# Attention scalars as rows in four 32-partition strips of a pair of groups, and the reset gate's recurrent product made early for three of four kept groups

## The chip, the cores and the metric

One core of a Trainium2 chip runs the kernel. The metric is the device time of one execution in microseconds; shorter is better. All arithmetic is float32 except for a small part at the start.

## The reference

The input is a graph of 50,000 nodes with 128 values each and 25,000 directed edges sorted by their target. Two layers follow one another, each inside `x = layernorm(x + layer(x))`, and the normalisation is without weights.

Layer 0 is two graph convolutions with a relu in between: `h = x @ W`, and each node gets the sum over its incoming edges of `h[src] * dinv[src] * dinv[dst]`, plus its own `h * dinv^2`, plus a bias.

Layer 1 is a gated update. With `y` the output of the first normalisation:

```
att = sigmoid(y[src] @ W_att[:128] + y[dst] @ W_att[128:] + b_att)
messages = (y[src] @ W_msg + b_msg) * att
agg = sum of messages by dst
r = sigmoid(agg @ W_ih_r + y @ W_hh_r + biases)
z = sigmoid(agg @ W_ih_z + y @ W_hh_z + biases)
n = tanh(agg @ W_ih_n + bias + r * (y @ W_hh_n + bias))
h = (1 - z) * n + z * y
out = gamma * (h - mean) * rsqrt(var + eps) + beta    (mean and var over all nodes)
```

The two parts of the change are the attention scalars (two numbers per node, `y @ W_att` in its two halves) and `y @ W_hh_r`, the reset gate's recurrent product.

## The kernel before

**Tiling.** The nodes are padded to 98 groups of 512 (`NG`, `GN`), each group being four tiles of 128 nodes (`J`). In SBUF a group is either 128 x 512 with nodes on the partitions (four tiles beside one another) or transposed, with the 128 values on the partitions and the 512 nodes along the row. Groups go in pairs to the DRAM tables. For the last 58 groups (index 40 and up, `KEPT`, `FREE`) the candidate's recurrent product and later `h` stay in SBUF (`keep`); the first 40 groups, the unkept ones, go through the tables HN and HT.

**Passes.** After the set-up the program runs four passes over the groups, and each engine runs its own part of a pass as a software pipeline: `step` is called once per step t, and `group_of(k)` is group t - k. Semaphores order the engines. The passes are: the graph convolutions (165 to 607 us in the profile), the norm pass (from 611 us to about 1000), the GRU pass (to about 1477) and the final normalisation. A pass's neighbours' rows are fetched by POOL with three indirect gathers per group (L916), all of a pass in one sequence; the gathers of the GRU pass read the table MT and start only when every row of MT is stored.

**The norm pass, step by step for a group g.** SP loads the group's own rows (OWN, L775). TensorE aggregates the gathered rows with a one-hot matrix (L1700, 10 passes), VectorE adds the own rows (L1396) and makes the row statistics, ScalarE normalises (L1046) into `n_m`. Four steps after the aggregation TensorE transposes the four tiles (L1718), ScalarE copies them out as `n_T` (L1054): that is `y` with the values on the partitions. Two steps later `products` (L1721) runs on TensorE: the candidate's recurrent product (L1683), for every second group the reset gate's recurrent product too (L1689), and the attention scalars, one product per tile of 128 nodes, with the tile of y as the stationary weights and `watt_sb`, 128 x 2, as the moving operand:

```
for j in range(J):
    last = nc.tensor.matmul(bank[4 + g.slot(2)][:, 2 * j:2 * j + 2], y[:, j * P:(j + 1) * P], watt_sb[:], start=True, stop=True)
```

So the two scalars of each node come out in columns, with the nodes on the partitions. VectorE reads them (L1426, L1427): the target's half into `AD_ALL`, both into the two last columns of the group's rows `n_m`, which SP stores to MT (L783). ScalarE copies the recurrent products out (L1061, L1069), and SP stores the early gates to the table HR (L792). The banks 6 and 7 alternate between the candidate's and the gate's product, and two pages hold the copied gates.

**The GRU pass.** For each group, TensorE aggregates with the attention-weighted one-hot (L1776) and makes the products of the three gates: reset (L1761 recurrent, L1763 from the aggregate), candidate (L1765), update (L1768 recurrent, L1769). Where `gate_early` holds, the recurrent part of the reset gate isn't multiplied: SP loads it from HR (L828), ScalarE copies it into the PSUM bank (L1119) and L1763 adds to it. `gate_early` holds for even groups from 2 to 94, 47 in number. ScalarE makes the sigmoids and the tanh, VectorE the elementwise part.

**Order.** Every engine executes its steps in the order in which the code issues them. `norm_end` does the rest of the norm pass for the last four groups (`LATE` = 94 and up): their recurrent products, and the transposes of `AD_ALL` whose rows the GRU pass broadcasts. Two variants of the passes exist, one for edges that don't fit the windows; the profile shows the other one (`run_flat`, mode FAST).

## Time and profile before

| | us |
|---|---|
| median of three runs | 1654.78 (1654.08 to 1657.28) |
| the profiled execution | 1649.74 |
| its span, first to last instruction | 1647.7 |
| TensorE busy (share of the span) | 1449.4 (88%) |
| VectorE | 1366.7 (83%) |
| ScalarE | 1193.8 (72%) |
| POOL | 1004.2 (61%) |

PE is TensorE's matmul stream and PEld its weight loads, DVE is VectorE, ACT ScalarE, POOL GpSimd, SP SyncE; an engine's name with a q is its queue. Busy time is time within instructions, not time on the path that sets the end; the matmuls' ends are modelled, and a run of matmuls is recorded about 0.16 us longer than the time to the next one. A float32 product stands as two instructions, a transpose as one. "issue" is a wait for nothing that the profile shows. The GRU pass and both ends of the norm pass can be told by the line numbers named above.

### The profile page before, as it was taken

Reading aid. Unit: us, or ns where it says so; the run is one execution under the profiler, and the core shown is the slowest. Engines: PE = TensorE matmul, PEld = TensorE weight load, DVE = VectorE, ACT = ScalarE, POOL = GpSimd, SP = SyncE. Lnnn points to the kernel's source line nnn. Section 1 sums busy time; section 2 is a strip of 40 time slices with the busy share of each in tenths; the row PEclk is TensorE's granted clock in tenths of the full one; section 3 lists DMA queues with packets and bytes.
Section 4 is the critical chain, followed back from the end, with each engine's and each line's share of the span. In section 5 each row is a group of like instructions: output and inputs, shape, how many; then the busy total and the mean of one; then the engine's idle time right before and its main releaser. Section 6 shows DMA issues by size and latency. Waiting matters only on the chain.

```text
span 1647.7 us, 30493 instructions
## 1 busy us (share of the span) xinstructions
PE 1449.4 (88%) x7514; PEld 1018.9 (62%) x7514; DVE 1366.7 (83%) x4576; ACT 1193.8 (72%) x2905; POOL 1004.2 (61%) x1014
## 2 busy tenths in 40 slices
PE   6400999999999977999999999999999999996775
PEld 2200677777777766788888885555555555555654
DVE  7838698888888867788888883999999999987887
ACT  6874355555555545888888885888888888876887
POOL 5000777666666627777777755767767767725453
PEclk9755999999999997999999998999999999999899
DMA  8899899999999956999999987999976666647998
GB/s 304 298 324 373 259 343 353 341 314 286 288 286 286 284 200 191 347 371 371 342 299 300 299 291 254 282 297 299 289 225 186 181 179 182 183 146 294 398 408 340
DMA packets 226520, 473.41 MB, mean 287 GB/s; under 512 B 37304, under 2 KB 39026, under 8 KB 226368
## 3 DMA queue, kind: packets, MB, share of 16 engines
q1 hardware_dynamic: 197680, 412.79, 70.5%
q0 software_dynamic: 28688, 58.89, 15.6%
q8 instruction: 59, 0.97, 0.2%
q14 instruction: 93, 0.76, 0.1%
HBM read 283.30 MB, written 188.24 MB: 286 GB/s over the span
## 4 chain that ended last, share of the span: by engine, by line
PE 60%; POOL 16%; DMA 8%; issue 6%; DVE 6%; ACT 4%; SPq 0%; ACTq 0%; DVEq 0%; POOLq 0%
POOL gath L916 15%; PE bank L1669 10%; PE bank L1661 10%; PE bank L1776 5%; PE bank L1763 5%; PE bank L1651 5%; PE bank L1769 5%; PE bank L1765 5%; PE bank L1768 5%; DMA XP<-room 4%; PE bank L1761 2%; ACT room L1147 2%; DMA out_y<-room 2%; PE bank L1700 2%; DVE gath L1528 2%
## 5 line engine op out<-in xcount | busy, mean ns | idle before, releaser
L916 POOL DMA_INDIRECT gath<-MT,ROWI x294 | 325.5, 1107 | 152.5 <-issue 98.5
L916 POOL DMA_INDIRECT gath<-XP,ROWI x294 | 297.4, 1011 | 190.0 <-DMA XP<-room 66.0
L916 POOL DMA_INDIRECT gath<-G,ROWI x294 | 278.8, 948 | 115.9 <-issue 89.0
L1017 ACT ACTIVATE room<-bank,b_sb 128x512 f32<-128x512 f32 x196 | 124.2, 684 | 171.6 <-PE bank L1661 171.6
L1669 PEld LDWEIGHTS bank<-w_sb,room 128*128 128x128 f32 x1568 | 190.3, 192 | 46.4 <-issue 46.4
L1669 PE MATMUL bank<-w_sb,room 128*128 128x128 f32 x1568 | 190.7, 275 | 0.0
L1661 PE MATMUL bank<-room,w_sb 128*128 128x512 f32 x392 | 184.2, 592 | 0.0
L1700 PE MATMUL bank<-gath,onehot 128*128 128x128 f32 x980 | 140.2, 293 | 20.2 <-DMA gath<-G,ROWI 18.3
L1046 ACT ACTIVATE room<-room,st_m,st_r 128x128 f32<-128x128 f32 x384 | 157.1, 481 | 0.1
L1792 PE MATMUL bank<-ident,room 128*128 128x128 f32 x784 | 111.7, 294 | 44.3 <-ACT room L1147 39.3
L1025 ACT ACTIVATE room<-bank,DINV 128x128 f32<-128x128 f32 x392 | 112.0, 368 | 44.7 <-PE bank L1669 44.3
L1700 PEld LDWEIGHTS bank<-gath,onehot 128*128 128x128 f32 x980 | 123.8, 201 | 21.8 <-issue 16.6
L1792 PEld LDWEIGHTS bank<-ident,room 128*128 128x128 f32 x784 | 92.5, 151 | 64.1 <-ACT room L1147 38.5
L1728 PEld LDWEIGHTS bank<-watt_sb,room 128*128 128x128 f32 x784 | 104.2, 194 | 45.0 <-issue 45.0
L1147 ACT ACTIVATE room<-bank,p_m,p_r 128x128 f32<-128x128 f32 x332 | 118.6, 484 | 13.2 <-DVE p_m L1548 13.2
L1776 PEld LDWEIGHTS bank<-onehot,gath 128*128 128x128 f32 x588 | 90.7, 191 | 49.2 <-issue 45.4
L1375 DVE SCALAR_TENSOR_TENSOR room<-room,DINV 128x128 f32<-128x128 f32 x392 | 110.7, 342 | 5.9 <-issue 5.9
L1475 DVE SCALAR_TENSOR_TENSOR onehot<-iota_b,LOC,room 128x192 f32<-128x192 f32 (+1 forms) x294 | 98.6, 391 | 18.9 <-ACT room L1113 18.8
L1113 ACT ACTIVATE room<-room,gath 128x192 f32<-128x192 f32 (+1 forms) x294 | 106.1, 427 | 6.9 <-issue 3.5
L1356 DVE TENSOR_TENSOR room<-bank,room 128x512 f32<-128x512 f32 x98 | 67.8, 692 | 48.8 <-PE bank L1651 48.7
L1651 PE MATMUL bank<-onehot,gath 128*128 128x192 f32 (+1 forms) x588 | 102.1, 310 | 3.7 <-DMA gath<-XP,ROWI 3.7
L1400 DVE TENSOR_SCALAR onehot<-iota_b,LOC,WD 128x256 f32<-128x256 f32 (+1 forms) x294 | 101.5, 404 | 2.4 <-DMA OWN<-room 2.4
(230 smaller groups left out, 3291.4 us busy)
## 6 DMA issues: line engine op xcount, KB each, us to landing
MT<-room SPq DMA_DIRECT2D x98, 260.0 KB, 4.2
XP<-room SPq DMA_DIRECT2D x49, 512.0 KB, 5.1
room<-in_xT SPq DMA_DIRECT2D x98, 256.0 KB
room<-DQ SPq DMA_DIRECT2D x98, 256.0 KB
G<-room SPq DMA_DIRECT2D x98, 256.0 KB, 4.8
OWN<-room SPq DMA_DIRECT2D x98, 256.0 KB, 5.0
room<-OWN SPq DMA_DIRECT2D x98, 256.0 KB, 5.0
YT<-room SPq DMA_DIRECT2D x98, 256.0 KB, 3.1
```

Source lines behind the costliest of these rows:

```text
L916: nc.gpsimd.indirect_dma_start(gath[k][:, w, 0:width], None, rows, bass.IndirectOffsetOnAxis(ap=ROWI[:, at:at + 1], axis=0)).then_inc(land ...
L1017: last = nc.scalar.activation(rows[k], bank[2 + 2 * k + h][:], ACT.Relu, bias=b1_sb[:, h:h + 1])
L1025: last = nc.scalar.activation(a_g[k][:, own], bank[6 + g.slot(2)][:, own], ACT.Copy, scale=DINV[:, bass.ds(g.index * J + j, 1)])
L1046: last = nc.scalar.activation(n_m[g.slot(8)][:, j * DM:j * DM + D], n_z[k][:, j * D:(j + 1) * D], ACT.Identity, bias=st_m[k][:, j:j + 1], ...
L1147: last = nc.scalar.activation(o_o[k][:, j * D:(j + 1) * D], bank[k][:, j * D:(j + 1) * D], ACT.Identity, bias=p_m[k // 4][:, m:m + 1], sca ...
L1375: last = nc.vector.scalar_tensor_tensor(a_r[k][:, own], a_g[k][:, own], DINV[:, bass.ds(g.index * J + j, 1)], a_xb[k][:, own], ALU.mult, A ...
L1651: last = nc.tensor.matmul(bank[k][:, at:at + n], gath[g.slot(4)][:, w, 0:D], onehot[k][:, at:at + n], start=True, stop=True)
L1661: last = nc.tensor.matmul(bank[2 + 2 * k + h][:], w1_sb[:, h * P:(h + 1) * P], a_T[k], start=True, stop=True)
L1669: last = nc.tensor.matmul(bank[6 + k][:, j * D:(j + 1) * D], rows[k][:, j * P:(j + 1) * P], w2_sb[:, h, :], start=(h == 0), stop=(h == 1))
L1700: last = nc.tensor.matmul(bank[k][:, j * D:(j + 1) * D], onehot[k][:, first:first + P], gath[g.slot(4)][:, w, 0:D], start=(i == 0), stop=( ...
L1776: last = nc.tensor.matmul(bank[k][:, at:at + n], gath[g.slot(4)][:, w, 0:D], onehot[k][:, at:at + n], start=True, stop=True)
L1792: last = nc.tensor.matmul(out_bank[:, tile], rows[:, tile], ident[:], is_transpose=True, start=first and j == 0, stop=not first and j == J ...
```

## The change

The attention scalars are now made once per pair of groups. `wpair_sb` holds, for each half of the pair, a 128 x 4 matrix that has `W_att`'s two columns at the half's place and zeros at the other. It is the stationary operand, and a tile of y, 128 x 128, is the moving one. For tile j the 4 result rows go to partitions 32j to 32j + 3 of bank 4, and the second half adds to the first. So the scalars come out in rows. VectorE copies the 128 x 128 block to SBUF, TensorE transposes it into bank 5, and VectorE reads the four columns per tile from there, for both groups at once. The store to MT moves from lag 8 to lag 9.

The early reset gates keep the even groups and get the groups 41, 45, ..., 93: in the kept part three of four groups, 61 in number instead of 47. The candidate's product now always uses bank 6 and the gate's bank 7; four pages hold the gates in the norm pass and four in the GRU pass. Space for a page comes from writing the squares' unused output (`c_sq`) into the unused ends of the two one-hot buffers.

```
-GATES_OF_SLOT = [len(range(first, LATE + 2, 4)) for first in (4, 2)]
-GATES = sum(GATES_OF_SLOT)
+GATED = (0, 2), (0, 1, 2)
+EARLY = [index for index in range(2, LATE + 1) if index % 4 in GATED[index >= FREE]]
+GATES_OF_SLOT = [len([index for index in EARLY if index % 4 == k]) for k in range(4)]
+GATES = len(EARLY)
...
-        return self.c % 2 == 0 and not (self.fixed and not 2 <= self.index < LATE + 2)
+        return self.index in EARLY if self.fixed else self.c % 4 in GATED[self.kept]
...
+        wpair_sb = sb("wpair_sb", [P, 2, 4])
+        att_rows = [w12_sb[:, u * P:(u + 1) * P] for u in range(2)]
...
-        onehot = several("onehot", 2, [P, W * WIDE])
+        onehots = sb("onehots", [P, 2, W * WIDE])
+        onehot = [onehots[:, u, :] for u in range(2)]
+        c_sq = onehots[:, :, GN:W * WIDE]
...
-        n_m = pages[18:26]
-        n_gr = [page[:, 0:GN] for page in pages[16:18]]
+        n_m_all = room[:, page_at[2]:page_at[10]]
+        n_m = [n_m_all[:, k * J * DM:(k + 1) * J * DM] for k in range(8)]
+        n_gr = [page[:, 0:GN] for page in pages[16:18] + pages[26:28]]
...
-        c_gr = (pages[27][:, 0:GN], w12_sb[:])
+        c_gr = (pages[27][:, 0:GN], w12_sb[:], gr_page, c_hn[3])
...
-                if g := group_of(8):
+                if g := group_of(9):
                     k = g.slot(8)
                     wait(sp, n_mc, g.done())
                     sp.dma_start(half_of_pair(MT, g), n_m[k][:]).then_inc(n_mst[k], 16)
+                if g := group_of(8):
...
-                sp.dma_start(group_of_table(HR, g), n_gr[g.gate_slot()]).then_inc(gr_moved[g.gate_slot()], 16)
-
-            run_pass(sp, norm, 8, unroll=8)
+                sp.dma_start(group_of_table(HR, g), n_gr[g.slot(4)]).then_inc(gr_moved[g.slot(4)], 16)
+
+            run_pass(sp, norm, 9, unroll=8)
...
-                        wait(sp, gr_copied, NG + GATES + g.gate() - 2)
-                        sp.dma_start(c_gr[g.gate_slot()], group_of_table(HR, g)).then_inc(gr_moved[g.gate_slot()], 16)
+                        wait(sp, gr_copied, NG + GATES + g.gate_page_freed())
+                        if g.c % 4 == 3:
+                            wait(sp, c_t1, FREE)
+                        sp.dma_start(c_gr[g.slot(4)], group_of_table(HR, g)).then_inc(gr_moved[g.slot(4)], 16)
...
-                nc.scalar.activation(kept(g) if g.kept else n_h[k], bank[6 + g.gate_slot()][:], ACT.Copy).then_inc(n_hk, 1)
+                nc.scalar.activation(kept(g) if g.kept else n_h[k], bank[6][:], ACT.Copy).then_inc(n_hk, 1)
...
-                    nc.scalar.activation(bank_r[0][:], c_gr[k], ACT.Copy).then_inc(gr_copied, 1)
+                    nc.scalar.activation(bank_r[g.slot(2)][:], c_gr[k], ACT.Copy).then_inc(gr_copied, 1)
...
-            nc.vector.scalar_tensor_tensor(watt_sb[:], bank[7][:, D:D + 2], -1.0 / D, watt_sb[:], ALU.mult, ALU.add)
+            link(nc.vector.memset(wpair_sb[:], 0.0))
+            for q2 in range(2):
+                nc.vector.scalar_tensor_tensor(wpair_sb[:, q2, 2 * q2:2 * q2 + 2], bank[7][:, D:D + 2], -1.0 / D, watt_sb[:], ALU.mult, ALU.add)
...
-                g = group_of(7)
-                if g is None or g.fixed and g.index >= NG - 7:
-                    g = group_of(8)
-                    if g and g.fixed and g.index < NG - 7:
-                        g = None
-                if g:
-                    both = bank[4 + g.slot(2)][:, 0:2 * J].rearrange("p (j a) -> p j a", j=J)
+                if (g := group_of(8)) and g.c % 2:
+                    at = P * (g.c // 2 % 2)
+                    cols = bank[5][:, at:at + P].rearrange("p (j r) -> p j r", j=J)[:, :, 0:4].rearrange("p j (q a) -> p q j a", q=2)
+                    wait(dve, n_mt, NG + g.pair() + 1)
+                    nc.vector.tensor_copy(AD_ALL[:, bass.ds(g.index * J - J, 2 * J)].rearrange("p (q j) -> p q j", q=2),
+                                          cols[:, :, :, 1:2].rearrange("p q j a -> p q (j a)"))
+                    both = n_m_all[:, (g.slot(8) - 1) * J * DM:(g.slot(8) + 1) * J * DM].rearrange("p (q j d) -> p q j d", q=2, j=J)
+                    nc.vector.tensor_tensor(both[:, :, :, D:DM], cols, batt_sb[:].unsqueeze(1).unsqueeze(1).to_broadcast([P, 2, J, 2]),
+                                            ALU.add).then_inc(n_mc, 2)
+                if (g := group_of(7)) and g.c % 2:
+                    at = P * (g.c // 2 % 2)
                     wait(dve, n_mm, g.done())
-                    nc.vector.tensor_copy(AD_ALL[:, bass.ds(g.index * J, J)], both[:, :, 1:2].rearrange("p j a -> p (j a)"))
-                    nc.vector.tensor_tensor(by_tile(n_m[g.slot(8)][:])[:, :, D:DM], both,
-                                            batt_sb[:].unsqueeze(1).to_broadcast([P, J, 2]), ALU.add).then_inc(n_mc, 1)
+                    wait(dve, n_mt, NG + g.pair() - 1)
+                    nc.vector.tensor_copy(att_rows[g.c // 2 % 2], bank[4][:, at:at + P]).then_inc(n_mr, 1)
...
-                if g.c % 2:
-                    wait(pe, n_hk, g.freed(1))
-                else:
-                    wait(pe, gr_copied, NG + min(g.gate() - 1, GATES) if g.fixed else NG + g.gate() - 1)
-                nc.tensor.matmul(bank[6 + g.gate_slot()][:], whh_sb[:, 2 * D:3 * D], n_T[g.slot(4)], start=True, stop=True).then_inc(n_hn, 1)
+                wait(pe, n_hk, g.freed(1))
+                nc.tensor.matmul(bank[6][:], whh_sb[:, 2 * D:3 * D], n_T[g.slot(4)], start=True, stop=True).then_inc(n_hn, 1)
                 if g.gate_early() and not (g.fixed and g.index >= LATE):
                     reset_gate(g)
 
             def reset_gate(g):
-                wait(pe, n_hk, g.freed(1))
-                nc.tensor.matmul(bank[7 - g.gate_slot()][:], whh_sb[:, 0:D], n_T[g.slot(4)], start=True, stop=True).then_inc(n_gp, 1)
+                wait(pe, gr_copied, NG + g.gate() - 1)
+                nc.tensor.matmul(bank[7][:], whh_sb[:, 0:D], n_T[g.slot(4)], start=True, stop=True).then_inc(n_gp, 1)
...
+                if (g := group_of(7)) and g.c % 2:
+                    attention_columns(g)
...
-                wait(pe, n_mc, g.freed(2))
-                for j in range(J):
-                    last = nc.tensor.matmul(bank[4 + g.slot(2)][:, 2 * j:2 * j + 2], y[:, j * P:(j + 1) * P], watt_sb[:], start=True, stop=True)
-                last.then_inc(n_mm, 1)
+                if g.c % 2:
+                    attention_rows(g)
+
+            def attention_rows(g):
+
+                at = P * (g.c // 2 % 2)
+                wait(pe, n_mr, NG + g.pair())
+                for half in range(2):
+                    y = n_T[(g.c - 1 + half) % 4]
+                    for j in range(J):
+                        last = nc.tensor.matmul(bank[4][32 * j:32 * j + 4, at:at + P], wpair_sb[:, half, :], y[:, j * P:(j + 1) * P],
+                                                start=(half == 0), stop=(half == 1), skip_group_check=True)
+                last.then_inc(n_mm, 2)
+
+            def attention_columns(g):
+
+                at = P * (g.c // 2 % 2)
+                wait(pe, n_mr, NG + g.pair() + 1)
+                wait(pe, n_mc, g.done() - 2)
+                nc.tensor.transpose(bank[5][:, at:at + P], att_rows[g.c // 2 % 2], ident[:]).then_inc(n_mt, 1)
```

## Rows read from the trace of the kernel before

**Rows 1.** The page: busy time of the engines, and shares of the chain
```profile
PE 1449.4 (88%) x7514; PEld 1018.9 (62%) x7514; DVE 1366.7 (83%) x4576; ACT 1193.8 (72%) x2905; POOL 1004.2 (61%) x1014
...
PE 60%; POOL 16%; DMA 8%; issue 6%; DVE 6%; ACT 4%; SPq 0%; ACTq 0%; DVEq 0%; POOLq 0%
```
**Rows 2.** Stretches: length, busy us (instructions) by engine, TensorE clock, DMA share, GB/s
```profile
640.00:790.00 150.00, 147.82 (x981) 119.92 (x982) 122.72 (x697) 121.77 (x290) 113.42 (x121) 0.99 0.98 347
800.00:980.00 180.00, 179.64 (x1204) 145.16 (x1204) 153.51 (x867) 151.77 (x362) 135.83 (x144) 1.00 0.92 303
1200.00:1470.00 270.00, 270.00 (x857) 147.31 (x856) 245.67 (x514) 239.29 (x540) 182.74 (x164) 1.00 0.64 182
```
**Rows 3.** Timeline of POOL: start, us, instruction [idle before]; first, last G, first MT
```profile
611.34 0.94 POOL L916 DMA_INDIRECT gath<-G,ROWI  x1 [26.56 <-DMA G<-room]
...
978.47 0.94 POOL L916 DMA_INDIRECT gath<-G,ROWI  x1 [0.30 <-issue]
1002.31 0.94 POOL L916 DMA_INDIRECT gath<-MT,ROWI  x1 [22.90 <-issue]
```
**Rows 4.** Timeline of TensorE over a pair of groups of the norm pass
```profile
905.03 1.36 PE L1700 MATMUL bank<-gath,onehot 128*128 128x128 f32 x10
906.23 0.60 PE L1718 MATMUL bank<-ident,room 128*128 128x128 f32 x4
906.66 1.02 PE L1683 MATMUL bank<-room,whh_sb 128*128 128x512 f32 x2
907.52 1.02 PE L1689 MATMUL bank<-room,whh_sb 128*128 128x512 f32 x2
908.38 0.95 PE L1728 MATMUL bank<-watt_sb,room 128*128 128x2 f32 x8
909.19 1.36 PE L1700 MATMUL bank<-gath,onehot 128*128 128x128 f32 x10
...
912.50 1.36 PE L1700 MATMUL bank<-gath,onehot 128*128 128x128 f32 x10
```
**Rows 5.** Waits, 860 to 960 us: who for whom, us in total, times, longest
```profile
PE bank L1700 <- DMA gath<-G,ROWI: 0.4, 1, 0.4
```
**Rows 6.** Waits in the GRU pass, 1200 to 1470 us
```profile
POOL gath L916 <- issue: 41.4, 136, 0.3
POOL gath L916 <- PE bank L1776: 33.6, 28, 1.4
...
ACT room L1106 <- PE bank L1763: 23.4, 29, 0.8
DVE room L1484 <- ACT room L1106: 18.4, 30, 0.6
```
**Rows 7.** Timeline of TensorE over a pair of groups of the GRU pass
```profile
1301.15 1.02 PE L1763 MATMUL bank<-room,wc_sb 128*128 128x512 f32 x2
...
1305.46 1.02 PE L1761 MATMUL bank<-room,whh_sb 128*128 128x512 f32 x2
1306.31 1.02 PE L1763 MATMUL bank<-room,wc_sb 128*128 128x512 f32 x2
...
1310.62 1.02 PE L1763 MATMUL bank<-room,wc_sb 128*128 128x512 f32 x2
```
**Rows 8.** Groups by line, ScalarE: copies of early gates (busy, mean ns | idle before)
```profile
L1119 ACT ACTIVATE bank<-w_sb 128x512 f32<-128x512 f32 x24 | 14.0, 583 | 0.0
```
**Rows 9.** Timeline of TensorE behind the norm pass, and the forms of L1737
```profile
1000.56 1.06 PE L1737 MATMUL bank<-ident,DSQ 128*128 128x128 f32 x4
1001.42 1.91 PE L1689 MATMUL bank<-room,whh_sb 128*128 128x512 f32 x2
...
L1737 PE MATMUL bank<-ident,DSQ 128*8 128x128 f32 x1 | 0.4, 421 | 0.0
```
**Rows 10.** One line's instructions: 128x128 copies from PSUM by VectorE (min/median/max ns)
```profile
L1320 DVE COPY gath<-bank x4: 267/280/291, 93.7 to 94.3; 128x128 f32<-128x128 f32 x3, 8x128 f32<-8x128 f32 x1
```
**Rows 11.** Loads of OWN (L775)
```profile
DMA to landing us min/median/max: 2.6/5.0/5.6
```
**Rows 12.** Chain of waits at the end of the norm pass: start, us, what
```profile
995.65 3.22 PE bank L1728 x16
...
999.16 2.04 DMA MT<-room
```

More of the change, by code:

```diff
@@ L123, in gate_early, with steady, gate_page_freed, gates_until_page_before @@
     def gate_early(self):
-        return self.c % 2 == 0 and not (self.fixed and not 2 <= self.index < LATE + 2)
-    def gate(self):
-        return self.i * (self.unroll // 2) + self.c // 2
-    def gate_slot(self):
-        return self.c // 2 % 2
+        return self.index in EARLY if self.fixed else self.c % 4 in GATED[self.kept]
+    def steady(self, of):
+        if self.fixed:
+            return of(self.index)
+        near = (64 if self.kept else 24) // self.unroll
+        at = near * self.unroll + self.c
+        step = of(at + self.unroll) - of(at)
+        return self.i * step + (of(at) - near * step)
+    def gate(self):
+        return self.steady(lambda index: len([e for e in EARLY if e <= index]))
+    def gate_page_freed(self):
+        def gates_until_page_before(index):
+            same = [e for e in EARLY if e < index and e % 4 == index % 4]
+            return len([e for e in EARLY if same and e <= same[-1]])
+        return self.steady(gates_until_page_before)
     def gate_dma(self):
-        return 16 * (self.i * (self.unroll // 4) + (self.c // 2 - 1) // 2 + 1)
+        return self.steady(lambda index: 16 * len([e for e in EARLY if e <= index and e % 4 == index % 4]))
     def gate_dma_freed(self):
-        return 16 * (self.i * (self.unroll // 4) + (self.c // 2 - 1) // 2)
+        return self.steady(lambda index: 16 * len([e for e in EARLY if e < index and e % 4 == index % 4]))
     def pairs(self):
@@ L805, in stored @@
             def stored():
-                for k in range(2):
+                for k in range(4):
                     sp.wait_ge(gr_moved[k], rows_stored(k) + 16 * GATES_OF_SLOT[k])
@@ L1083, in norm_end @@
                 wait_all_dmas(act, h_st, 1, FREE)
-                for k in range(2):
+                for k in range(4):
                     act.wait_ge(gr_moved[k], rows_stored(k) + 16 * GATES_OF_SLOT[k])
@@ L1126, in gru @@
                     n = TAIL if g.fixed and g.index == NG - 1 else GN
-                    nc.scalar.activation(c_sq[:, 0:n], kept(g, 0, n) if g.kept else c_h[k], ACT.Square,
+                    rows = kept(g, 0, n) if g.kept else c_h[k]
+                    nc.scalar.activation(c_sq[:, :, 0:n // 2], rows.rearrange("p (a b) -> p a b", a=2), ACT.Square,
                                          accum_out=hsq[:, bass.ds(g.index, 1)]).then_inc(c_sqs, 1)
@@ L1822, in _ @@
                 pe.wait_ge(a_gs, NG)
[L1823 removed]
+                run_flat(lambda group_of: norm(group_of, FAST), 7, unroll=8)
                 norm_end()
```

14 lines of the change are left out of this document (7 added, 7 removed).

## Prediction, made before the changed kernel was run

> **What bounds the kernel now.** I read the page's engine line and its chain shares first [rows 1]. TensorE is busy 88% of the span and carries 60% of the chain; POOL carries 16%. So the next view was busy time by stage [rows 2]. The reader is to see that TensorE has next to no idle time in the norm pass from 800 to 980 us and none in the GRU pass from 1200 to 1470 us, and that VectorE and ScalarE are at 85% and 84% in the first, 91% and 89% in the second.
>
> A full TensorE isn't yet a bound, so I asked who paces the norm pass. The gathers of G start at 611.34 and the last of the 294 starts at 978.47 [rows 3]: 367.13 / 293 = 1.253 us each, 7.52 us for the six of a pair of groups. TensorE's rows for a pair [rows 4] run from 905.03 to 912.50: 7.47 us. The two paces are the same within 1%, and in 860 to 960 us TensorE waits for a gather once, for 0.4 us [rows 5], while POOL never waits for TensorE in this pass. So the norm pass is paced by the gathers, with TensorE just below. Taking work off TensorE there gives nothing by itself; adding some costs as soon as it is over 0.05 us a pair.
>
> In the GRU pass it is TensorE alone: POOL, ScalarE and VectorE all wait, for 33.6, 23.4 and 18.4 us of 270 [rows 6], and the chain of the first two ends at TensorE products. A pair takes 1310.62 - 1301.15 = 9.47 us [rows 7].
>
> **The change part by part.** Everything is summed against the profiled execution: 1649.74 us, span 1647.7. The median of the three runs is 1654.78, 5.0 us above it; I carry the difference over to the median.
>
> 1. Gates moved. Before, 47 groups (every even one from 2 to 94) have the reset gate's recurrent product made in the norm pass. After, groups 41, 45, ..., 93 come on top: 14 more. Each takes one 128x512 product off the GRU pass, 1306.31 - 1305.46 = 0.86 us as the step to the next product [rows 7]. 14 x 0.86 = 12.0 us off TensorE in the pass that it bounds. Each adds there one ScalarE copy of 583 ns [rows 8] (14 x 0.58 = 8.2 us) and one 256 KB load. ScalarE goes from 239.3 busy of 270 to 247.5 of 258 (96%), VectorE from 245.7 of 270 to 245.7 of 258 (95%), POOL is at 182.7 plus 41.4 of issue, 224 of 258. The copies lie beside the products and nothing passes TensorE, so I take the full 12.0; the other end, if ScalarE's order of work bites at three copies in four groups, is half of it, 6. The loads lie in a stretch at 182 GB/s [rows 2], and hide.
>
> 2. The same 14 gates in the norm pass. In the kept part a pair gets on average half a product more, 0.43 us. ScalarE is at 84% and gets 0.3 us a pair (88%). SP stores 14 x 256 KB more over some 198 us, 18 GB/s on top of 303, where the unkept part runs at 347 [rows 2]: hidden, and free of waits, as the copies now have four pages instead of two.
>
> 3. Attention as rows. Removed: per group eight passes with y as weights and 2 columns moving, 909.19 - 908.38 = 0.81 us, 1.62 a pair [rows 4]. That leaves 7.47 - 1.62 = 5.85 us, in the kept part 6.28. Added: one full transpose a pair, 0.11 us (four take 906.66 - 906.23 = 0.43 [rows 4]), and eight float32 products (two halves by four strips) with 4 columns of weights and 128 moving, in two passes each. A pass of 512 columns takes 0.43 us, so one of 128 takes 0.107 us. No row shows strips beside one another. Bounds: all four at once, 16 x 0.107 / 4 = 0.43 us a pair; one after another, 16 x 0.107 = 1.72, more than the 1.62 removed. The two passes of one strip can't overlap as they use the same cells, but the second pass of one and the first of the next strip can: 9 slots for 16 passes, 0.96 us. I take that, between the ends. The pair is then 6.28 + 0.11 + 0.96 = 7.35 us in the kept part against 7.52 of the gathers; pairs with two gates are 0.43 over that mean and pairs with one as much under, and the gathers land ahead only a little, so I charge 0.5 us once for it. Unkept pairs are at 6.92. Norm pass up to its last aggregation: +0.5.
>
> What a change of the array's shape costs: the trace has a product with 8 columns of weights behind three of 128, and the next begins 0.86 us after the first of the four, four even steps of 0.215 at the clock then granted [rows 9]; no gap. I take nothing. The Trainium skill says otherwise ("TensorEngine Tiling (Array Packing)", Key Properties): changing the tiling mode, not just the tile, drains the engine. By that rule each pair would pay two drains; it is the second rival below.
>
> 4. VectorE, per pair: four small readouts become a 128x128 copy from PSUM (280 ns [rows 10]) and two readouts. It stands at 85% in this pass, and the wait that it has there is for the same end of TensorE's step: nothing. The transpose of TensorE waits for the copy, but it is queued behind the next group's aggregation, transposes and product, some 3 us later. Without that cover it would cost about 0.5 us a pair.
>
> 5. SP. The messages' store moves one step later, and its wait (for a pair's readout) now stands ahead of the next load of OWN, which is then 2 steps ahead of its use instead of 3: 7.5 us against a landing of 5.6 at most [rows 11]. Nothing.
>
> 6. The end of the norm pass, which is serial and at the lower clock (1.2 GHz; the last 16 attention passes take 3.22 us) [rows 12]. Before: passes for two groups, readout, store, 2.04 us to land, first gather of MT at 1002.31. After: the strips wait for the last y, as the last group's passes did; at half clock 9 slots x 0.215 = 1.9 us from 996.3, then copy 0.3, transpose 0.5 with its start, two readouts 0.3, two waits: about 999.9 against 999.16, and a second message store issued right behind the first, 0.4. Together +1.1; between -0.3 (strips all at once) and +2.6 (one after another). In the stretch behind it, the recurrent products of the last four groups use one bank instead of two and each waits for the copy of the one before; some 0.9 us, beside gathers that take 3.75 us a group. Nothing. The memset and extra small operation at the start lie beside the first one-hots and loads: nothing.
>
> Sum: -12.0 + 0.5 + 1.1 = -10.4 us. Profiled execution 1639.3; median 1654.8 - 10.4 = 1644.4.
>
> **The rivals.**
> - Strips run one after another. Kept pair 6.39 + 1.72 = 8.11, 0.59 over the gathers, by 26 pairs (products of groups 40 to 91, before the last aggregation) = 15.3; unkept 5.96 + 1.72 = 7.68, 0.16 over, by 17 = 2.7; the end +3. 21.0 - 12.0 = +9.0: 1663.8, slower. For it: no row shows two products in the array at once, and TensorE's passes here follow one another strictly. Against: the strips share no cell and no output partition. It decides from R (the strips of a pair) = 7.52 - 6.39 = 1.13 us on; the gain is used up at about R = 1.13 + 10.9/26 = 1.55.
> - Changing the shape drains the array. The tail behind a run of passes is 0.17 us (the four transposes are busy 0.60 us and the next begins after 0.43 [rows 4]); into the strips and out again, 0.32 to 0.45 a pair. Kept pair 7.67 to 7.80, 0.15 to 0.28 over, by 26 = 4 to 7: 1648.3 to 1651.7. Against: [rows 9], if those 8 columns do change the shape.
> - ScalarE takes over the GRU pass, half of the 12 is given: 1650.4. For it: 96% busy and waits of its own on TensorE in between [rows 6]; against: 4% is still idle and the order gives it a free step every fourth group.
> - The change doesn't do what it says: the odd gates would still be multiplied in the GRU pass. The new test of gate_early governs both passes; I give it nothing.
>
> **How the numbers follow.** Forecast 0.52; one after another 0.16; drains 0.22; ScalarE 0.10. What a measurement can tell from no change is 0.2%, 3.3 us. Faster: 0.52, most of the drains (0.13) and of ScalarE's case (0.08), 0.73; within: 0.11, from the upper end of drains and mixed cases; slower 0.16. The range goes from 1641, where the end of the pass is shortened too and the runs scatter a little, to 1658, which takes in drains with a strip cost somewhat above 0.96; it leaves out the serial strips and little else.
>
> **What would show it.** Right: norm pass's gathers still 1.25 us apart with the last starting 367 us after the first; the strip passes of a pair start within about 1 us; TensorE waits for gathers in the norm pass; GRU quads of 18.1 us (4 x 4.31 + 0.86) in the kept part, where they are 18.94 now; ScalarE with three copies in four groups and small waits. Wrong: strip passes 0.107 us apart over 1.7 us with TensorE still full in the norm pass and the last aggregation well past 984; a gap at either edge of the strips; GRU quads that stay near 18.9 with ScalarE or VectorE without waits; a first gather of MT more than 3 us later than 1002.31 counted from the last gather of G.

## The result and the profile after

The changed kernel takes 1646.86 us in the median (four runs, 1645.73 to 1647.68) against 1655.84 of the kernel before on the same chip: a ratio of 0.9946, 95% interval 0.9929 to 0.9963, that is 9.0 us less. Forecast were 10.4 less.

The two profiled executions hide most of this: their spans are 1647.7 and 1645.2 us, as the profiled one of before (1649.74 us) ran 4.3 us or more under its four timed ones. Experiments 1 and 5 below profile each kernel once more. The table cuts all four executions at the same events; each entry is a difference of two start times of POOL's and TensorE's instructions, rounded to 0.1 us before subtracting ("2" is the second profile), and the six entries of a column make up the span. A reset product is the reset gate's product from the aggregate (L1763 before, L1809 after).

```
stretch (us)                              before  before,2  after  after,2
start to first gather of G                 611.3   610.0    610.8   613.2
first to last gather of G (norm pass)      367.2   367.4    368.2   368.5
last gather of G to first gather of MT      23.8    23.7     27.0    25.2
first gather of MT to first reset product   15.2    19.6     17.0    16.5
first to last reset product (GRU pass)     459.7   457.6    446.4   446.7
behind it                                  170.5   173.0    175.8   171.5
```

The GRU pass gives 12.1 us (means 458.65 and 446.55), the norm pass costs 1.1, its end 2.3. The first, fourth and last row hold code that the change doesn't touch, or hardly, and differ by up to 4.4 us between two executions of one kernel; a difference of two single profiles there says nothing. The border between the fourth and fifth row moves too. Both together, from the first gather of MT to the last reset product, are 474.9 and 477.2 us before, 463.4 and 463.2 after: 12.8 less.

The page of the kernel after, engine line and chain [rows 1]:

```profile
PE 1405.7 (85%) x7563; PEld 946.8 (58%) x7563; DVE 1365.9 (83%) x4529; ACT 1200.0 (73%) x2933; POOL 1005.3 (61%) x1014
...
PE 56%; POOL 17%; DMA 10%; issue 7%; DVE 6%; ACT 4%; SPq 0%; ACTq 0%; DVEq 0%; POOLq 0%
```

TensorE has lost 43.7 us of work, more than four times what the time fell by. Where that went is in the stretches of the kernel after (columns as in [rows 2]; the second one lies within the first):

```profile
800.00:980.00 180.00, 168.63 (x1234) 114.07 (x1227) 150.50 (x827) 152.51 (x368) 136.40 (x143) 0.99 0.95 318
970.00:980.00 10.00, 7.82 (x51) 5.79 (x50) 5.77 (x35) 5.63 (x15) 7.55 (x8) 0.83 0.82 269
1200.00:1440.00 240.00, 240.00 (x773) 132.14 (x772) 227.76 (x479) 227.70 (x520) 180.41 (x159) 1.00 0.75 211
```

In the norm pass TensorE had 0.4 us of idle time in 180 and has 11.4 now; POOL's work didn't move (136.40 against 135.83). In the GRU pass TensorE is as full as before, with fewer products to make. The waits of the norm pass, 640 to 985 us, of the kernel after (who, for whom, us, times, longest) name what it waits for [rows 5], and one wait that is new:

```profile
PE bank L1728 <- DMA gath<-G,ROWI: 24.7, 27, 2.5
...
DVE room L1424 <- DMA room<-OWN: 5.4, 11, 0.9
```

TensorE's timeline over a pair of groups of the norm pass [rows 4], kernel after:

```profile
903.80 0.62 PE L1766 MATMUL bank<-room,wpair_sb 128*4 128x128 f32 x16
905.26 1.35 PE L1728 MATMUL bank<-gath,onehots 128*128 128x128 f32 x10 [0.84 <-DMA gath<-G,ROWI]
...
908.60 0.27 PE L1775 MATMUL bank<-ident,w_sb 128*128 128x128 f32 x1
...
910.26 1.02 PE L1711 MATMUL bank<-room,whh_sb 128*128 128x512 f32 x2
911.22 0.62 PE L1766 MATMUL bank<-room,wpair_sb 128*4 128x128 f32 x16
911.77 1.38 PE L1728 MATMUL bank<-gath,onehots 128*128 128x128 f32 x10
```

The 16 strip passes take 911.77 - 911.22 = 0.55 us. The product ahead of them ends its turn at 910.26 + 0.86 = 911.12, so there is a gap of 0.10: 0.65 us in all for a pair's strips, where 0.96 were forecast and 1.62 stood before. The pair is 911.22 - 903.80 = 7.42 us long, 0.84 of it a wait for a gather.

And the GRU pass [rows 7], four kept groups, kernel after:

```profile
1301.09 1.02 PE L1809 MATMUL bank<-room,wc_sb 128*128 128x512 f32 x2
...
1314.01 1.02 PE L1807 MATMUL bank<-room,whh_sb 128*128 128x512 f32 x2
1314.87 1.02 PE L1809 MATMUL bank<-room,wc_sb 128*128 128x512 f32 x2
...
1319.17 1.02 PE L1809 MATMUL bank<-room,wc_sb 128*128 128x512 f32 x2
```

L1809 is the first product of a group whose gate was early; L1807 is the reset gate's recurrent product, now there once in four groups. Four groups take 1319.17 - 1301.09 = 18.08 us.

The end of the norm pass in the chain of waits, kernel after [rows 12]: start, us, what.

```profile
998.04 0.66 PE bank L1766 x16
...
999.44 0.17 DVE DSQ L1450
999.70 0.36 SPq L805
...
1000.97 0.65 SPq L805
1001.67 3.27 DMA MT<-room
...
1006.04 0.94 POOL gath L941
```

The last readout (L1453) is done at 999.69. Then SP issues message stores behind one another for 2.0 us, and the last takes 3.27 to land.

### The profile page after: what moved, and what is told of

The parts are those of the page before. It is cut to its first block, busy times and chain, and to the rows that moved or that the text cites. A ratio compares the mean times of both kernels' runs of the same rounds, so it can differ in the third digit from the quotient of the medians.

```text
span 1645.2 us, 30623 instructions
## 1 busy us (share of the span) xinstructions
PE 1405.7 (85%) x7563; PEld 946.8 (58%) x7563; DVE 1365.9 (83%) x4529; ACT 1200.0 (73%) x2933; POOL 1005.3 (61%) x1014
## 4 chain that ended last, share of the span: by engine, by line
PE 56%; POOL 17%; DMA 10%; issue 7%; DVE 6%; ACT 4%; SPq 0%; ACTq 0%; DVEq 0%; POOLq 0%
POOL gath L941 16%; PE bank L1700 10%; PE bank L1692 10%; PE bank L1822 5%; PE bank L1809 5%; PE bank L1682 5%; PE bank L1811 5%; PE bank L1815 5%; PE bank L1814 5%; DMA XP<-room 4%; DMA out_y<-room 2%; ACT room L1173 2%; PE bank L1807 2%; DVE gath L1559 2%; DMA gath<-G,ROWI 1%
## 5 line engine op out<-in xcount | busy, mean ns | idle before, releaser
L1728 PE MATMUL bank<-gath,onehots 128*128 128x128 f32 x980 | 140.4, 294 | 46.4 <-DMA gath<-G,ROWI 42.5
L1728 PEld LDWEIGHTS bank<-gath,onehots 128*128 128x128 f32 x980 | 125.1, 203 | 77.0 <-issue 63.0
L1822 PEld LDWEIGHTS bank<-onehots,gath 128*128 128x128 f32 x588 | 91.6, 192 | 52.5 <-issue 45.7
L1506 DVE SCALAR_TENSOR_TENSOR onehots<-iota_b,LOC,room 128x192 f32<-128x192 f32 (+1 forms) x294 | 98.6, 391 | 22.1 <-ACT room L1138 22.1
L1822 PE MATMUL bank<-onehots,gath 128*128 128x192 f32 (+1 forms) x588 | 102.6, 311 | 5.5 <-DVE onehots L1506 5.5
L1682 PE MATMUL bank<-onehots,gath 128*128 128x192 f32 (+1 forms) x588 | 102.1, 310 | 2.4 <-DMA gath<-XP,ROWI 2.4
L1711 PE MATMUL bank<-room,whh_sb 128*128 128x512 f32 x196 | 100.8, 596 | 2.0 <-ACT keep L1086 2.0
```

Source lines behind the costliest of these rows:

```text
L1682: last = nc.tensor.matmul(bank[k][:, at:at + n], gath[g.slot(4)][:, w, 0:D], onehot[k][:, at:at + n], start=True, stop=True)
L1728: last = nc.tensor.matmul(bank[k][:, j * D:(j + 1) * D], onehot[k][:, first:first + P], gath[g.slot(4)][:, w, 0:D], start=(i == 0), stop=( ...
L1822: last = nc.tensor.matmul(bank[k][:, at:at + n], gath[g.slot(4)][:, w, 0:D], onehot[k][:, at:at + n], start=True, stop=True)
```

## Experiments

Theory A, that of the prediction: the strips run beside one another, so the norm pass stays at the gathers' pace and takes 14 gates for nothing; the GRU pass gives their 12 us. Rival B: half of the gain comes from the strips themselves. The further ones ask where the rest is lost.

**1. The kernel before, once more** (e1_before_again).

> The kernel before, unchanged, for a second profile. The first profile of before (1649.74 us) lies some 5 us under its timed runs, and in it the stretch from the last reset-gate product of the GRU pass to the end takes 170.5 us, against 175.8 us in the changed kernel's profile. Theory A, scatter of one execution: this profile comes out nearer 1655 us, and the stretch behind the GRU pass is then 173 to 177 us. Theory B, the change makes the final pass slower: the stretch is again 170 to 171 us and the extra time lies elsewhere, in the set-up or the norm pass.

1653.76 us, span 1651.3, and the stretch behind the GRU pass takes 173.0 us, the lower edge of theory A, where the changed kernel has 175.8 and 171.5. Two profiles of each show no difference there; as the seven later kernels below have 171.0 to 176.8, a loss of some 2 us isn't excluded either. The start of the GRU pass on TensorE (start, us, instruction [idle before]):

```profile
1013.18 2.08 PE L1776 MATMUL bank<-onehot,gath 128*128 128x128 f32 x6 [3.48 <-DVE onehot L1475]
1015.05 4.91 PE L1642 MATMUL bank<-whh_sb,ident 128*128 128x384 f32 x8
```

In the profile of before that the prediction rests on, the idle time there was 0.28 us and L1642, the same work, took 2.74 us. So the unchanged kernel alone has 15.2 and 19.6 us from the first gather of MT to the first reset product; the changed one, with 17.0 and 16.5, lies between.

**2. Strips alone** (e2_strips_only).

```
-GATED = (0, 2), (0, 1, 2)
+GATED = (0, 2), (0, 2)
```

> The changed kernel with the early gates of before (even groups only), so that the attention strips stand alone. Theory A, the norm pass is paced by the gathers: the work taken off TensorE there gives nothing, the end of the norm pass is 3 to 4 us longer, and the time is 2 to 5 us over before, 1657 to 1661 us. Theory B, less work on TensorE also lets the norm pass run ahead: 3 us or more under before, 1652 us or less. The GRU pass takes what it takes in before either way, 459 to 460 us between first and last reset-gate product.

1654.93 us against 1653.59, ratio 1.0006 [0.9994, 1.0018]: nothing. Its waits in the norm pass:

```profile
PE bank L1728 <- DMA gath<-G,ROWI: 35.7, 39, 2.2
```

and its busy time from 800 to 980:

```profile
800.00:980.00 180.00, 159.59 (x1217) 109.40 (x1216) 152.37 (x842) 148.89 (x362) 136.34 (x144) 0.99 0.92 304
```

TensorE's 20 us of freed time are all idle; the gathers of G run from 613.8 to 981.5, 367.7 us, as before. B falls. A's mechanism holds, but its price doesn't: it had the end of the norm pass 3 to 4 us longer and the time 2 to 5 us up, and they are 1.4 and, by the ratio, 1.0 us.

**3. Gates alone**, with the attention of before (e3_gates_only).

```
-                if g := group_of(9):
+                if g := group_of(8):
...
-                if (g := group_of(7)) and g.c % 2:
-                    attention_columns(g)
...
-                if g.c % 2:
-                    attention_rows(g)
+                wait(pe, n_mc, g.freed(2))
+                for j in range(J):
+                    last = nc.tensor.matmul(bank[4 + g.slot(2)][:, 2 * j:2 * j + 2], y[:, j * P:(j + 1) * P], watt_sb[:], start=True, stop=True)
+                last.then_inc(n_mm, 1)
...
```

VectorE's readout and the folding of the weights go back with it; `GATED` stays `(0, 2), (0, 1, 2)`.

> The changed kernel with the attention as in before (tiles of y as weights, columns out), and the 14 more early gates. Theory A, TensorE decides as soon as a pair is over the gathers' 7.52 us: a kept pair has 7.47 + 0.43 = 7.90 us, 0.38 over, by 26 pairs = 10 us lost, against 12 to 13 us won in the GRU pass: 1652 to 1655 us, 2 us under before at most. Theory B, the strips are not needed for the gain: 1643 to 1648 us, as much as the whole change.

1652.31 us, ratio 0.9997 [0.9985, 1.0008]: nothing either. Its busy time from 800 to 980 us:

```profile
800.00:980.00 180.00, 180.00 (x1168) 142.23 (x1168) 144.61 (x816) 149.69 (x355) 134.38 (x141) 1.00 0.93 305
```

And of its waits of the norm pass, 640 to 995 us, one line:

```profile
POOL gath L941 <- PE bank L1723: 8.2, 18, 0.6
```

TensorE is full and POOL waits for it, which it does nowhere in that stretch of the kernel before. The last pass of the last aggregation starts at 995.4 instead of 985.0 and 984.2. The norm pass takes 372.0 us, 4.7 more than before, and its end 30.8, 7.1 more. The GRU pass is 452.1 us long, 6.6 less than before and 5.6 more than in the change. What it lacks is lost in its first groups:

```profile
1028.00:1050.00 22.00, 18.97 (x52) 9.63 (x51) 13.44 (x29) 14.16 (x32) 15.97 (x16) 0.84 0.69 204
```

TensorE stands idle for 3.0 us there, and its mean granted clock is 0.84; behind that stretch it has no idle time. Part of this is the border named above: the first reset product comes 14.7 us after the first gather of MT, sooner than in any column of the table, and from that gather to the last reset product it is 466.8 us, 9.2 less than before. So what the gates win is lost again in the norm pass and its end. Each half of the change is worth nothing, together they are worth 9 us: the strips make the room that the gates fill.

**4. All passes in one strip** (e4_one_strip): the products of all four tiles are written to partitions 0 to 3, so that none can run beside another; the attention scalars of tiles 1 to 3 are thereby left out.

```
-                        last = nc.tensor.matmul(bank[4][32 * j:32 * j + 4, at:at + P], wpair_sb[:, half, :], y[:, j * P:(j + 1) * P],
+                        last = nc.tensor.matmul(bank[4][0:4, at:at + P], wpair_sb[:, half, :], y[:, j * P:(j + 1) * P],
```

> The changed kernel with the products of all four tiles written to the first strip (partitions 0 to 3) instead of one strip each; the attention scalars of tiles 1 to 3 are thereby left out. The number and shape of the products stay. Theory A, the 16 passes of a pair take 0.55 us because strips run beside one another: here they run one after another, 16 x 0.107 = 1.7 us, a kept pair is about 8.1 us, and the time is 15 to 21 us over the changed kernel, 1662 to 1668 us. Theory B, a pass with 4 columns of weights is short by itself: still 0.55 to 0.7 us and 1645 to 1649 us. Theory C, two at a time by alternating passes: 0.96 us in four strips was excluded by the trace; here it would show as 16 even steps of 0.107 us all the same.

1670.47 us, ratio 1.0098 [1.0072, 1.0124]. TensorE's timeline:

```profile
908.47 1.91 PE L1766 MATMUL bank<-room,wpair_sb 128*4 128x128 f32 x16
910.31 1.38 PE L1728 MATMUL bank<-gath,onehots 128*128 128x128 f32 x10
...
916.30 1.91 PE L1766 MATMUL bank<-room,wpair_sb 128*4 128x128 f32 x16
```

The same 16 passes take 1.84 us in one strip and 0.55 in four, 3.3 times less. The pair is 916.30 - 908.47 = 7.83 us, over the gathers' 7.52, TensorE is busy all of 800 to 980, and the last pass of the last aggregation starts at 1013.9, 26 us later than in the change. This is the rival "one after another", with its price: 25 us on the change by the two ratios (1.0098 - 0.9948, times 1653), where the prediction had 19.4 and theory A 15 to 21. The norm pass pays 19.7 us more than before, near the 18.0 forecast for this rival; the end pays 10.0, where 3 were forecast.

**5. The changed kernel, once more** (e5_after_again).

> The changed kernel again, in five rounds beside the next three, as their base. All theories: 0.4 to 0.7% under before. In its profile, as in the first one, some 27 us from the last gather of G to the first of MT, and the GRU pass 446 to 447 us between first and last reset-gate product.

1644.42 us, ratio 0.9948 [0.993, 0.9967]; stretches in the table above. The GRU pass is as expected, the end of the norm pass isn't: 25.2 us, not some 27.

**6. One message store per pair of groups** (e6_pair_store), to take the issues out of the norm pass's end.

```
-                if g := group_of(9):
+                if (g := group_of(8)) and g.c % 2:
...
-                    sp.dma_start(half_of_pair(MT, g), n_m[k][:]).then_inc(n_mst[k], 16)
+                    sp.dma_start(MT[bass.ds(g.pair(), 1)].rearrange("a p b n -> (a p) (b n)"),
+                                 n_m_all[:, (k - 1) * J * DM:(k + 1) * J * DM]).then_inc(n_mst[k], 16)
...
```

> The changed kernel with one message store per pair of groups (520 KB) at the odd group's lag 8, instead of two of 260 KB at lag 9. Theory A, the end of the norm pass is longer because SP issues four message stores in a row behind the last y store (four issues took 2.70 us) and they land late: the first gather of MT comes 1.5 to 2.5 us sooner behind the last of G (24.5 to 25.5 us), and the time falls by 1 to 2.5 us against the changed kernel. Theory B, the end is longer by TensorE's and VectorE's extra steps: 27 us as before and no difference.

1646.17 us, ratio 0.9967 [0.995, 0.9984], beside 0.9948: no gain. Its chain at the same place:

```profile
998.94 0.24 SPq L806
...
999.22 4.91 DMA MT<-room
...
1005.24 0.94 POOL gath L943
```

One issue of 0.24 us is left of the 2.0, and the landing of 520 KB takes 4.91 us instead of 3.27. From the last readout to the first gather of MT it is 1005.24 - 998.94 = 6.30 us, as in the change (1006.04 - 999.69 = 6.35, and 6.48 in its second profile). The issues are not what sets this time. What does, the bytes that have to land or what else is on the queues, stays open. Theory B had the extra steps of TensorE and VectorE as the cause; those come ahead of the readout, and the account of step 6 below shows them shorter than before.

**7. The load of OWN one step ahead** (e7_own_ahead), to take the new wait of VectorE away.

```
-                if g := group_of(0):
+                if g := group_of(-1):
...
+            sp.dma_start(n_r[0], group_of_table(OWN, Group(0, 0, unroll=8))).then_inc(n_in[0], 16)
...
```

> The changed kernel with the load of OWN issued one step earlier, ahead of the wait for a pair's readout. Theory A, the moved wait makes OWN late (VectorE waits 5.4 us for it in 11 places of the norm pass), and these waits let TensorE cool and end later: they are gone, TensorE's last aggregation starts within 6 us of the last gather of G (7.2 now), and the time is 1 to 2 us shorter. Theory B, the gathers pace the pass and the waits cost nothing: they are gone and the time is the same within 0.7 us.

No wait of VectorE's L1425 for OWN is left. 1643.23 us, 0.9941 [0.992, 0.9962] against 0.9948, and first to last gather of G is 368.2 us as in the change. TensorE waits 28.3 us for gathers here, 24.7 in the change. By the times alone the two theories can't be told apart, as they lie 1 to 2 us from one another and the intervals reach 3.4 us either way; that the gathers keep their pace speaks for B.

**8. All kept groups gated** (e8_all_gates): 14 gates more.

```
-GATED = (0, 2), (0, 1, 2)
-EARLY = [index for index in range(2, LATE + 1) if index % 4 in GATED[index >= FREE]]
+GATED = (0, 2), (0, 1, 2, 3)
+EARLY = [index for index in range(2, LATE + 2) if index % 4 in GATED[index >= FREE]]
...
```

> The changed kernel with every kept group from 40 to 95 gated early: 14 more. Theory A, ScalarE and VectorE are next in the GRU pass: with four copies in four groups ScalarE needs some 4.47 us a group and VectorE 4.37 against TensorE's 4.31, where the changed kernel has 4.53 on average; the GRU pass is 2 to 4 us shorter (442 to 445 us), the norm pass the same (a kept pair at 7.4 us on TensorE), 1642 to 1645 us. Theory B, TensorE stays the bound: 14 x 0.86 = 12 us off the GRU pass, 434 us, 1635 us. Theory C, the norm pass's slack is used up: the last aggregation comes 3 us or more later and nothing is gained.

1638.28 us, 0.9904 [0.9885, 0.9923], 7.3 us under the change by the ratios; GRU pass 436.2 us. 14 x 0.86 = 12.0 would be 434.6; 10.4 came, nearer to theory B than to A. TensorE's timeline of this kernel, the first product of a group and of the next:

```profile
1300.11 1.08 PE L1815 MATMUL bank<-room,wc_sb 128*128 128x512 f32 x2
...
1304.48 1.08 PE L1815 MATMUL bank<-room,wc_sb 128*128 128x512 f32 x2
```

ScalarE's timeline, one operation of a group and of the next:

```profile
1300.55 0.67 ACT L1121 ACTIVATE room<-bank,brz_sb 128x512 f32<-128x512 f32 x1
...
1304.92 0.67 ACT L1121 ACTIVATE room<-bank,brz_sb 128x512 f32<-128x512 f32 x1
```

Busy time in the GRU pass, same kernel, and one of its waits there (PEld is TensorE's weight load, L1820 the update gate's recurrent product):

```profile
1200.00:1440.00 240.00, 240.00 (x774) 130.85 (x772) 233.13 (x494) 238.14 (x546) 188.49 (x164) 1.00 0.82 234
...
PEld bank L1820 <- ACT room L1121: 9.1, 38, 0.2
```

A group is 4.37 us, not TensorE's 4.31, ScalarE is busy 238.14 of 240, and TensorE waits for its sigmoid to free a bank, which the change does nowhere in these 240 us: with a fourth copy in four groups ScalarE has become a bound beside TensorE. With three of four, as in the change, it isn't yet.

**9. TensorE's filler products ahead of the first aggregation** (e9_dummies_ahead), so that the clock is kept through the idle time at the start of the GRU pass.

```
                         nc.tensor.matmul(bank_z[k][:], whh_sb[:, D:2 * D], c_y[k], start=True, stop=False)
+                    busy(8, 7, 3 * D)
...
                     last.then_inc(c_agg, 1)
-                    if g.fixed and g.index == 0:
-                        busy(4, 7, 3 * D)
```

`busy` makes products whose result nobody reads.

> The changed kernel with the four dummy products at the start of the GRU pass (they only keep TensorE's clock up) replaced by eight ahead of the first aggregation. Theory A: TensorE stands idle 5.5 to 6 us before the first aggregation, comes back at 1.2 GHz, and the dummies behind it take 3.3 to 4.3 us on the chain where they took 2.7 in before's first profile; ahead of it they lie in the wait, the clock stays at 2.4 GHz and the first reset-gate product comes 3 to 5 us sooner, 1640 to 1642 us where the changed kernel had 1644.4 (0.9948 of before). Theory B: the start of the GRU pass is paced by the gathers of MT, which come every 3.75 us and land 5 us later; the first product comes sooner, the fourth group's doesn't, and the time is the same within 1 us.

The first three aggregations in TensorE's timeline, this kernel:

```profile
1021.44 1.14 PE L1823 MATMUL bank<-onehots,gath 128*128 128x128 f32 x6 [1.01 <-DVE onehots L1506]
1023.94 1.14 PE L1823 MATMUL bank<-onehots,gath 128*128 128x128 f32 x6 [1.36 <-DVE onehots L1506]
...
1030.05 2.05 PE L1823 MATMUL bank<-onehots,gath 128*128 128x128 f32 x6 [2.40 <-DVE onehots L1506]
```

The clock is kept for two groups (1.14 us for the six products, 2.07 in the change at 1015.96) and lost before the third, and TensorE waits all the same: 1646.86 us, 0.9954 [0.9941, 0.9966], no gain. It goes as theory B says: the first reset product comes 13.7 us after the first gather of MT instead of 17.0 and 16.5, and the GRU pass is longer by as much, 449.8 us. The gathers of MT start 1.25 us apart from 1011.18 on: the first groups go at their pace.

**10 to 12. Sums and more gates.** e10_best is 8 with 7 and 9; e12_all_dummies is 8 with 9; e11_unkept_gates is 8 with nine gates more, in the unkept groups:

```
-GATED = (0, 2), (0, 1, 2, 3)
+GATED = (0, 1, 2), (0, 1, 2, 3)
```

> Every kept group gated early (as in the run before it), the load of OWN one step earlier, and the eight dummy products ahead of the first aggregation. Theory A for each: against 0.9904 of before for the gates alone, OWN gives 0 to 1 us and the dummies 0 to 4; 0.988 to 0.990, 1633 to 1637 us. Theory B: the pieces at the pass's border are hidden behind the gathers, 0.9904 again.

> As the second of this set without the earlier load of OWN, to part the two. Theory A: within 1 us of that one, because the gathers pace the norm pass. Theory B: 1 to 2 us longer, because late OWN rows delay its end.

> Every kept group gated early and in the unkept part the groups 5, 9, ..., 37 too (9 more). Theory A, the DMA engines are full in the unkept part of the norm pass (share 1.04, 380 GB/s): the nine further stores of 256 KB there take 9 x 0.7 = 6 us of them, landings are later, TensorE waits, and what the GRU pass wins (9 x 0.86 = 7.7 us on TensorE at most, with DMA at 95% there as well) is given back: within 2 us of every kept group alone, 1637 to 1641 us. Theory B, TensorE alone matters: 7 us less, 1631 us.

e10: 1637.25 us, 0.9894 [0.9879, 0.991]. e12: 1634.15, 0.9884 [0.9869, 0.99]. Both intervals overlap that of e8, 0.9904 [0.9885, 0.9923], and one another; neither edit adds anything that shows. e12 was expected within 1 us of e10 or longer, and lies 3.1 us under it; four runs of each don't tell that from nothing. e11: 1630.77 us, 0.9852 [0.9838, 0.9867], the fastest of all; its interval ends below those of e10 and e12. Its busy time, from 640 to 790 us, where the products of most of the unkept groups lie, and from 800 to 980:

```profile
640.00:790.00 150.00, 137.96 (x984) 92.13 (x984) 119.83 (x651) 119.56 (x292) 113.41 (x121) 0.98 0.97 347
800.00:980.00 180.00, 179.29 (x1282) 119.32 (x1281) 157.01 (x858) 161.55 (x390) 136.38 (x144) 1.00 0.99 343
```

And two of its waits in the norm pass, 640 to 985 us:

```profile
DVE room L1428 <- DMA room<-OWN: 23.9, 30, 2.0
...
PE bank L1732 <- DMA gath<-G,ROWI: 4.6, 4, 2.0
```

DMA is at 0.97 and 0.99, and the loads of OWN come late 30 times, 23.9 us in all, 26 of them before 800 us; in e8 it was 5 times, 3.1 us. The gathers still run 368.3 us from first to last, TensorE's waits for them are nearly used up (4.6 us of 24.7 left), and the GRU pass is 428.9 us long, 7.3 less than in e8, of the 9 x 0.86 = 7.7 that the gates are worth. It goes as theory B says; theory A's loss in the norm pass doesn't come.

## Why the prediction came out as it did

- **What bounds.** Held. The norm pass is paced by gathers, 367.2 us before and 368.2 after, with TensorE just below: experiment 2 gives nothing for 20 us less work there, and in 3, with 14 gates more and no strips, the last aggregation comes 10.4 us later.
- **Step 1, gates moved, -12.0.** Held. Four groups take 18.08 us, 18.1 forecast. TensorE is busy 458.07 and 457.60 us in the GRU pass before, 445.85 and 445.86 after; the pass is 12.1 us shorter. The rival that ScalarE takes over needs a fourth copy (experiment 8), and costs 0.06 us a group then, not half of the gain.
- **Step 2, hidden in the norm pass.** Held with the strips, and only with them.
- **Step 3, strips 0.96 us a pair, no cost for the change of shape.** Both terms missed, with opposite signs. The 16 passes take 0.55 us and not nine slots of 0.107. TensorE's timeline, kernel after, cut off at 911.3, 911.4, 911.5 and 911.6, counts them as they start:

```profile
911.22 0.29 PE L1766 MATMUL bank<-room,wpair_sb 128*4 128x128 f32 x4
911.22 0.40 PE L1766 MATMUL bank<-room,wpair_sb 128*4 128x128 f32 x8
911.22 0.51 PE L1766 MATMUL bank<-room,wpair_sb 128*4 128x128 f32 x12
911.22 0.62 PE L1766 MATMUL bank<-room,wpair_sb 128*4 128x128 f32 x16
```

 They start in four rounds of four, some 0.11 us apart; the records don't name the strip of a pass. That passes of one strip don't overlap fits this, and fits experiment 4, where the 16 passes of one strip take 1.84 us. What failed is that the prediction let each strip begin a slot after its neighbour: all four begin together. Four rounds are 0.44 us, the lower bound, so the other 0.11 of the 0.55 lies behind them. And the edge does cost: 0.10 us ahead of the strips too, though [rows 9] showed none. A gap at an edge was among the prediction's own signs of being wrong. TensorE's weight loads, kernel after, show where:

```profile
908.17 0.14 PEld L1775 LDWEIGHTS bank<-ident,w_sb 128*128 128x128 f32 x1 [0.24 <-issue]
...
911.22 0.33 PEld L1766 LDWEIGHTS bank<-room,wpair_sb 128*4 128x4 f32 x16 [0.76 <-issue]
911.77 0.41 PEld L1728 LDWEIGHTS bank<-gath,onehots 128*128 128x128 f32 x3 [0.22 <-issue]
```

 A load is otherwise made ahead, under the product before it, as that at 908.17 is for the product at 908.60. The first one of the strips starts with its own product at 911.22, and the one behind the strips at 911.77, when they are over. The Trainium skill's rule ("TensorEngine Tiling (Array Packing)", Key Properties), that changing the tiling mode drains the engine, agrees with this. Experiment 4 has the same gap of 0.10 us ahead of its strips (907.51 + 0.86 to 908.47 in the same timeline), so it belongs to the 4-column shape and not to the strips being beside one another. Whether the 8 columns of [rows 9] change the mode, no run tells. The rival by that rule has both of its edges in the trace and its size too big: about 0.2 us in and out, where it had 0.32 to 0.45. Strips and edges together are 0.65 us against 0.96, so a pair has more room than forecast. What the norm pass lost is 1.1 us, forecast 0.5.
- **Step 4, VectorE.** Nothing forecast. VectorE is busy 150.50 of 180 us there, 153.51 before [rows 2]; experiment 2 has this step with the strips, and shows no cost.
- **Step 5, OWN.** That no wait would come missed: there are 11, up to 0.9 us. "Nothing" for the time holds as far as experiment 7 can tell, which removes them without a gain that shows.
- **Step 6, the end of the norm pass, +1.1.** Sized too small, and its two parts missed with opposite signs. Counted from the last gather of G, the first of MT came 23.8 and 23.7 us later before, 27.0, 25.2 and 25.1 later after (the last is experiment 2): 1.4 to 3.3 more. The first profile lies over the 3 us that the prediction had named as a sign of being wrong, the others well under. Counted from the start of the last aggregation it is 18.4 and 18.1 us before and 19.9 in all three with strips, so 1.6 more without the scatter ahead of it. Up to the last readout it got shorter, not 0.7 longer: 13.5 and 13.4 us against 15.3 and 13.8. The prediction had the strips there at 1.2 GHz, 1.9 us; they took 0.66 (998.04, shown above), with a granted clock of 1.00 from 990 to 1000 us, where before had 0.73 and 0.78. That the readout was put at 999.9 and came at 999.69 is luck: the last strips began at 998.04, where 996.3 was forecast. From the readout to the first gather it is 6.4 and 6.5 us against 3.2 and 4.2: 2.7 more, where 0.4 was put down for a second message store. In the change some 5.3 of it are the store (2.0 of issue, 3.27 of landing), against 2.04 of landing in [rows 12] and 3.09 in experiment 1:

```profile
996.94 3.09 DMA MT<-room
```

 In the first profile of after a late gather adds to the end: its last aggregation starts 7.2 us behind the last gather of G, 5.3 in the second. TensorE's timeline, kernel after:

```profile
973.79 2.48 PE L1728 MATMUL bank<-gath,onehots 128*128 128x128 f32 x10 [2.18 <-DMA gath<-G,ROWI]
```

 Behind an idle time of 2.18 us the ten aggregation passes take 2.48 us instead of 1.28 to 1.38, at 1.2 GHz; the row of 970 to 980 above has the mean clock at 0.83. In the second profile of the kernel after, that stretch has a clock of 1.00.
- **The sum.** -12.0 + 0.5 + 1.1 was forecast; the stretches give -12.1 + 1.1 + 2.3 = -8.7, the medians -9.0 and -8.4. The three rows left out of this add up to +2.6 in the means of the table, within their scatter. The mechanism held: the gates' 12 us came, and the norm pass took them in. The end of the norm pass was sized too small, and in the strips' term the passes, put too high, outweighed the edges that were left out.

## What to carry to other kernels

Where two stages have different bounds, work can be moved into the one with slack; if that stage has none on the engine concerned, first make room in it, though that alone gives nothing. Judge the parts of such a change together: here each was worth 0, both 9 us. And stop only where the next engine is full: the pass that took the gates had slack for 23 more of them, worth another 16 us (from experiment 9, which is no faster than the change, to e11 on the same chip: 1646.86 to 1630.77).

## What the runs showed of the hardware

- 16 float32 passes of 128 columns moving against 4 columns of weights take 0.55 us spread over four strips and 1.84 in one. In four strips they start four at a time, the rounds 0.11 us apart.
- Going into the strips costs 0.10 us and coming out about as much, with one strip as with four. It shows in the weight load, which starts with its own product instead of ahead of it.
- A DMA share of 0.97 over 150 us and 0.99 over 180, with loads late 30 times, cost the gathers nothing (368.3 against 368.2 us). Here a full DMA share wasn't by itself a reason against more stores.
- Stores of 260 KB issued behind one another and one of 520 KB took the same time from the last readout to the first gather, 6.35 and 6.30 us, in one profile of each.
